# Attention matrix by rank-64 factors: Gram matrix times value weights, per-head products in two column halves, and a new step order

**Trace summary.** The page is one execution under the profiler, slowest core; times in us unless marked ns, Lnnn a source line. Parts: engine busy times, 40 slices in busy tenths (PEclk is TensorE's granted clock), DMA queues, the critical chain, the costliest instruction groups (busy, mean ns, idle before and its releaser), DMA issues.

```text
span 409.0 us, 9190 instructions
## 1 busy us (share of the span) xinstructions
PE 393.0 (96%) x2818; PEld 364.1 (89%) x2818; DVE 355.8 (87%) x969; ACT 242.2 (59%) x569; POOL 115.3 (28%) x271
## 2 busy tenths in 40 slices
PE   4999999999999999999999999999999999999856
PEld 3888899999999999999999999999999999999745
DVE  6477898989898889998988998989888999898996
ACT  4656665666556656665565566655655666556342
POOL 4034122333332223333322233333222333331100
PEclk9999999999999999999999999999999999999998
DMA  8940000000000000000000000000000000000000
GB/s 222 315 136 0 2 2 14 15 13 13 13 13 13 5 8 13 13 13 13 13 13 12 1 13 13 13 13 13 13 13 0 13 13 13 13 13 14 14 15 26
DMA packets 11358, 11.19 MB, mean 27 GB/s; under 512 B 761, under 2 KB 10962, under 8 KB 11346
## 3 DMA queue, kind: packets, MB, share of 16 engines
q1 hardware_dynamic: 11346, 11.04, 9.0%
HBM read 6.84 MB, written 4.19 MB: 27 GB/s over the span
## 4 chain that ended last, share of the span: by engine, by line
PE 89%; DVE 5%; POOL 1%; DMA 1%; ACT 1%; issue 1%; SPq 0%; POOLq 0%
PE ps_m L842 27%; PE ps_h L892 9%; PE ps_gb L828 7%; PE ps_gb L831 7%; PE ps_gb L827 7%; PE ps_h L884 5%; PE ps_x L777 3%; PE ps_m L811 3%; PE ps_up L875 2%; PE ps_up L872 2%; PE ps_gate L872 2%; PE ps_up L871 2%; PE ps_gate L875 2%; PE ps_gate L871 2%; PE ps_x L852 2%; PE ps_x L775 2%
## 5 line engine op out<-in xcount | busy, mean ns | idle before, releaser
L370 ACT COPY GB<-ps_gb 128x512 f32<-128x512 f32 x128 | 75.1, 587 | 102.1 <-PE ps_gb L831 101.7
L842 PE MATMUL ps_m<-GB,A_T 128*128 128x128 f32 x1024 | 135.3, 276 | 0.1
L842 PEld LDWEIGHTS ps_m<-GB,A_T 128*128 128x128 f32 x1024 | 127.5, 191 | 7.0 <-ACT GB L370 5.4
L295 POOL TENSOR_TENSOR var<-mv,eps 128x2 f32<-128x2 f32 x64 | 28.0, 438 | 262.5 <-DVE mv L462 262.5
L827 PE MATMUL ps_gb<-B_hi,G_hi 128*128 128x512 f32 x128 | 61.0, 477 | 0.0
L831 PE MATMUL ps_gb<-B_hi,G_lo 128*128 128x512 f32 x128 | 50.9, 398 | 0.0
L828 PE MATMUL ps_gb<-B_lo,G_hi 128*128 128x512 f32 x128 | 50.9, 397 | 0.0
L892 PE MATMUL ps_h<-wd_T,hz_T 128*128 128x128 f32 x372 | 48.1, 280 | 1.2 <-ACT hz_T L388 1.2
L892 PEld LDWEIGHTS ps_h<-wd_T,hz_T 128*128 128x128 f32 x372 | 45.2, 196 | 1.7 <-ACT hz_T L388 1.7
L298 POOL TENSOR_TENSOR rstd<-var,half 128x2 f32<-128x2 f32 x64 | 44.6, 697 | 5.0
L544 DVE TENSOR_TENSOR h<-ps_up,silu 128x352 f32<-128x352 f32 x62 | 32.5, 524 | 15.0 <-ACT silu L404 14.3
(11 more groups left out here) (149 smaller groups left out, 765.6 us busy)
## 6 DMA issues: line engine op xcount, KB each, us to landing
out_dram<-x_all SPq DMA_DIRECT2D x31, 128.0 KB, 1.7
x_all<-in_L_attn_x_dram SPq DMA_DIRECT2D x1, 3840.0 KB, 16.4
wq_in<-in_L_attn_Wq_dram SPq DMA_DIRECT2D x1, 512.0 KB, 3.7
wk_in<-in_L_attn_Wk_dram SPq DMA_DIRECT2D x1, 512.0 KB, 4.7
wv_in<-in_L_attn_Wv_dram SPq DMA_DIRECT2D x1, 512.0 KB, 6.9
wo_in<-in_L_attn_Wo_dram SPq DMA_DIRECT2D x2, 256.0 KB, 7.7
x_all<-in_L_attn_x_dram SPq DMA_DIRECT2D x2, 128.0 KB, 5.8
ffn_in<-in_L_ffn_w_down_dram SPq DMA_DIRECT2D x1, 176.0 KB, 6.8
```

Of the source, the lines that this page charges most:

```text
L370: nc.scalar.copy(GB[:, c, :], ps_gb[c % 2][:, :]).then_inc(s_gbs, 1)
L842: mm = nc.tensor.matmul(ps_m[:, M_], A_T[:, 4 * c + k, :], GB[:, c, k * D:(k + 1) * D], start=first, stop=last)
```

**Timings so far.**

- time, median of 3 runs: 412.27 us
- profiled execution, span: 409.0 us
- TensorE matmul (PE) busy: 393.0 us, 96%
- TensorE weight load (PEld) busy: 364.1 us, 89%
- VectorE (DVE) busy: 355.8 us, 87%
- ScalarE (ACT) busy: 242.2 us, 59%
- GpSimd (POOL) busy: 115.3 us, 28%
- chain that ended last: PE 89%, DVE 5%
- granted TensorE clock: full speed but for the last slice

**Computes.**

```python
q, k, v = (x @ Wq + bq), (x @ Wk + bk), (x @ Wv + bv)      # x is layernormed; reshaped to (b, l, 16, 64)
scores = einsum('blhd,bmhd->bhlm', q, k) * scale            # no softmax
out = einsum('bhlm,bmhd->blhd', scores, v).reshape(b, l, 1024) @ Wo + bo
x = x + out
n = layernorm(x)
h = silu(fp4(n) @ fp4(w_gate).T) * (fp4(n) @ fp4(w_up).T)   # fp4: blocks of 16, scale = max/6
x = x + fp4(h) @ fp4(w_down).T
```

**Patch.** B_h is no longer formed. The value weights are kept as one 128 x 1024 matrix in high and low parts, and per sequence TensorE forms GV = G Wv in two groups of 512 columns. For each head it then forms R_h = (G Wv_h)ᵀ A_hᵀ, 64 x 128, in float32: the stationary operand is the head's 64 columns of GV, and even heads go to PSUM partitions 0 to 63, odd heads to 64 to 127, so that two heads fill a 128 x 128 block. M is the sum of eight products of such a block with the matching 128 rows of Wo. ScalarE copies two groups of GV and two groups of R. The order of the steps of TensorE, ScalarE and VectorE is new; the first layernorm runs two sequences ahead instead of one; sequences 1 to 3 are loaded before Wo; the setup centres Wv by a product with a constant matrix in place of transposes and of the B_h products; the loop of each engine ends two steps earlier and those two are unrolled.

```diff
-        wkv_T = [sb(f"w{n}_T", [P, NP, P]) for n in "kv"]
+        w_last = sb("w_last", [P, 2, NP])
+
+
+        wk_T = sb("wk_T", [P, NP, P])
         wq_T = sb("wq_T", [P, H, P])
-        wo_in = sb("wo_in", [P, H, D])
+        wo_in = sb("wo_in", [P, NP, D])
         A_T = sb("A_T", [P, H, P])
-        B_hi = sb("B_hi", [P, H * D], F32R)
-        B_lo = sb("B_lo", [P, H * D], F32R)
+        centre = sb("centre", [P, P])
+        last_row = sb("last_row", [1, P])
+        bv_row = sb("bv_row", [1, HD])
+        wv_hi = sb("wv_hi", [P, HD], F32R)
+        wv_lo = sb("wv_lo", [P, HD], F32R)
...
-        GB = sb("GB", [P, NC, 512])
+        GV = sb("GV", [P, HD])
+        R_T = sb("R_T", [P, NP, P])
...
-            def gb_copy(i, c):
-                after(act, s_gbp, i, NC, c + 1)
-                nc.scalar.copy(GB[:, c, :], ps_gb[c % 2][:, :]).then_inc(s_gbs, 1)
+            def gv_copy(i, c):
+                after(act, s_gvp, i, 2, c + 1)
+                nc.scalar.copy(GV[:, 512 * c:512 * c + 512], ps_gb[c][:, :]).then_inc(s_gvs, 1)
+
+            def r_copy(i, c):
+                after(act, s_rp, i, 2, c + 1)
+                nc.scalar.copy(R_T[:, 4 * c:4 * c + 4, :].rearrange("p a b -> p (a b)"),
+                               ps_gb[c][:, :]).then_inc(s_rs, 1)
 
...
             def step(i, s):
                 X, U, V = i - 1, i - 2, i - 3
-                if have(i):
-                    gb_copy(i, 0)
-                if have(U):
-                    xz_high_part(U)
                 if have(V):
                     h_square(V)
                 if have(i):
-                    gb_copy(i, 1)
+                    gv_copy(i, 0)
+                    gv_copy(i, 1)
+                if have(U):
+                    xz_high_part(U)
                 if isinstance(i, int) and i == 2:
                     ffn_copies()
                 if have(i):
-                    gb_copy(i, 2)
+                    r_copy(i, 0)
+                    r_copy(i, 1)
                 if have(X):
 
                     after(act, s_sh2, X)
+                    ln_apply(lambda t: seq(X, t * D, D), lambda t: xn[:, t * D:(t + 1) * D], rstd2, shift2, s_xn)
                 if have(U):
                     silu_of(U, 0)
-                if have(X):
-                    ln_apply(lambda t: seq(X, t * D, D), lambda t: xn[:, t * D:(t + 1) * D], rstd2, shift2, s_xn)
-                if have(i):
-                    gb_copy(i, 3)
-                if have(i + 1):
-
-                    after(act, s_sh1, i + 1)
-                if have(U):
-                    silu_of(U, 1)
-                if have(i + 1):
-                    ln1_apply(i + 1, 1 - s)
-                if have(V) and not have(i):
-                    hT_copies(V, ps_h)
+                if have(i + 2):
+
+                    after(act, s_sh1, i + 2)
+                    after(act, s_gram, i)
+                    ln1_apply(i + 2, s)
                 if have(X):
                     after(act, s_xy, X)
                     nc.scalar.activation(xsq[:, :], xy[:, :], ACT.Square, scale=C2_ROOT).then_inc(s_xsq, 1)
-                if have(V) and have(i):
+                if have(U):
+                    silu_of(U, 1)
+                if have(V):
                     hT_copies(V, ps_h)
                 if have(i + 1):
                     gram_copies(i + 1, 1 - s)
...
             def step(i, s):
                 X, U, V, W = i - 1, i - 2, i - 3, i - 4
-                if isinstance(i, int) and i < 2:
-                    dve.wait_ge((s_x1in, s_xrest)[i], 16)
                 if have(X):
                     ln_stats(X, stat2, s_st2)
+                if have(V):
+                    after(dve, s_hsq, V)
+                    q_u(hsq[:, :], hy[:, :], hu[:, :], s_hq)
+                if have(X):
 
                     after(dve, s_st2, X, T)
                 if have(W):
                     output(W)
                 if have(X):
                     ln_aggr(stat2, mv2, s_mv2)
+                if have(V):
+                    q_q(hsq[:, :], hu[:, :], hq[:, :], s_hq, V)
                 if have(U):
                     xz_low_part(U)
-                if have(i + 1):
-                    ln_stats(i + 1, stat1, s_st1)
-
-                    after(dve, s_st1, i + 1, T)
                 if have(V):
-                    after(dve, s_hsq, V)
-                    q_u(hsq[:, :], hy[:, :], hu[:, :], s_hq)
-                if have(i + 1):
-                    ln_aggr(stat1, mv1, s_mv1)
+                    q_z(hsc, hq[:, :], hz[:, :], HW, s_hq, s_hz, V)
+                if isinstance(i, int) and i == X_FIRST - 2:
+                    dve.wait_ge(s_xrest, 16)
+                if have(i + 2):
+                    ln_stats(i + 2, stat1, s_st1)
                 if isinstance(i, int) and i < 3:
                     (ffn_quantise_1, ffn_quantise_2, ffn_low_parts)[i]()
-                if have(V):
-                    q_q(hsq[:, :], hu[:, :], hq[:, :], s_hq, V)
-                if have(U):
-                    h_product(U, 0)
-                if have(V):
-                    q_z(hsc, hq[:, :], hz[:, :], HW, s_hq, s_hz, V)
+                if have(i + 2):
+
+                    after(dve, s_st1, i + 2, T)
+                    after(dve, s_var1, i + 1, 2)
                 if have(X):
                     after(dve, s_xn, X, T)
                     q_max(xsc, xn[:, :], s_xq)
+                if have(i + 2):
+                    ln_aggr(stat1, mv1, s_mv1)
+                if have(X):
                     q_scale(xsc, s_xq, X)
+                if have(U):
+                    h_product(U, 0)
+                if have(X):
                     q_recip(xsc, s_xq, X)
-                if have(U):
-                    h_product(U, 1)
-                if have(X):
-                    q_div(xsc, xn[:, :], xy[:, :], XW, s_xq, s_xy, X)
-                if have(U):
-                    after(dve, s_h, U, T)
-                    q_max(hsc, h[:, :], s_hq)
-                if have(X):
-                    after(dve, s_xsq, X)
-                    q_u(xsq[:, :], xy[:, :], xu[:, :], s_xq)
-                if have(U):
-                    q_scale(hsc, s_hq, U)
                 if have(i):
                     after(dve, s_mp, i)
                     nc.vector.tensor_tensor(M_sb[:, :], ps_m[:, M_], bo_row[:, :], ALU.add).then_inc(s_ms, 1)
                 if have(X):
+                    q_div(xsc, xn[:, :], xy[:, :], XW, s_xq, s_xy, X)
+                if have(U):
+                    h_product(U, 1)
+                if have(X):
+                    after(dve, s_xsq, X)
+                    q_u(xsq[:, :], xy[:, :], xu[:, :], s_xq)
+                if have(i):
+
+                    after(dve, s_o, i)
+                    nc.vector.tensor_tensor(seq(i), ps_m[:, O_], seq(i), ALU.add).then_inc(s_x1, 1)
+                if have(X):
                     q_q(xsq[:, :], xu[:, :], xq[:, :], s_xq, X)
-                if have(U):
-                    q_recip(hsc, s_hq, U)
+                if have(i):
+
+                    after(dve, s_x1, i)
+                if have(U):
+                    after(dve, s_h, U, T)
+                    q_max(hsc, h[:, :], s_hq)
                 if have(X):
                     q_z(xsc, xq[:, :], xz[:, :], XW, s_xq, s_xz, X)
+                if have(U):
+                    q_scale(hsc, s_hq, U)
                 if have(i + 1):
                     gram_low_part(i + 1)
-                if have(i):
-
-                    after(dve, s_o, i)
-                    nc.vector.tensor_tensor(seq(i), ps_m[:, O_], seq(i), ALU.add).then_inc(s_x1, 1)
+                if have(U):
+                    q_recip(hsc, s_hq, U)
                 if isinstance(i, int) and i == 1:
                     ffn_quantise_3()
-                if have(i):
-
-                    after(dve, s_x1, i)
                 if have(U):
                     q_div(hsc, h[:, :], hy[:, :], HW, s_hq, s_hy, U)
 
...
+            def wv_centred(c):
+
+                cols = slice(512 * c, 512 * c + 512)
+                nc.tensor.matmul(ps_gb[c][:, :], centre[:, :], wqkv_in[2][:, cols], start=True, stop=False)
+                nc.tensor.matmul(ps_gb[c][:, :], last_row[:, :], bv_row[:, cols], start=False,
+                                 stop=True).then_inc(s_wvp, 1)
 
...
-            def gb(i, c):
+            def gv(i, c):
 
                 if c == 0:
                     after(pe, s_ghi, i)
-                if c < 2:
-                    after(pe, s_gbs, i - 1, NC, c + 3)
-                else:
-                    after(pe, s_gbs, i, NC, c - 1)
+                after(pe, s_rs, i - 1, 2, c + 1)
                 if isinstance(i, int) and i == 0:
 
-                    pe.wait_ge(s_blo, c + 1)
+                    pe.wait_ge(s_wvlo, c + 1)
                 cols = slice(512 * c, 512 * c + 512)
-                nc.tensor.matmul(ps_gb[c % 2][:, :], G_hi[:, :], B_hi[:, cols], start=True, stop=False)
```

(146 more changed lines are left out.)

65 lines of the change are left out of this document (28 added, 37 removed).

**After the run.** The kernel now needs 19.1% more time.

The changed kernel takes 491.16 us (489.32 to 492.55, four runs), the kernel before 412.15 us in the same comparison: ratio 1.191, interval 1.187 to 1.195. The change costs 79 us.

A forecast was written before the change was run, and what follows sets the result against it. TensorE bounded the kernel; the bound was to move to VectorE (10.3 us), giving a 10.6 us step. Saving 0.83 us over some 31 steps, 26 us, plus about 1 us of setup gave 385 us, between 374 and 401.

The forecast's parts named there:

- The bound moves to VectorE: Steady step: TensorE's work falls to 9.9 us, below VectorE's unchanged 10.3 us, so VectorE sets the step.
- a step of 10.6 us: Steady part: VectorE's 10.3 us plus small semaphore gaps and a wait at the step's start.
- VectorE's sum: VectorE's work in a steady step: 10.3 us, unchanged by the change.
- A wait at the step's start for the square on ScalarE: Start of each step: a wait counted with small semaphore gaps in the 10.6 us step; no separate size given.
- TensorE's step of 9.9 us: TensorE's work per steady step after the change: 11.43 - 6.4 + 1.56 + 1.66 + 1.66 us.
- 1.66 or 3.3 us: The 32 head-product instructions: 3.3 us one after the other, half if even and odd heads run side by side.
- The three groups forecast at 1.56, 1.66 and 1.66 us: TensorE per step: two 512-column groups 1.56 us, head sum of 16 instructions 1.66 us, overlapped head products 1.66 us.
- The rest of the step: TensorE's step outside the changed products: 11.43 us less 6.4 us for the old products, taken as unchanged.
- The gain of 27 us: Whole kernel: 0.83 us in each of some 31 full steps, 26 us, plus about 1 us from the setup.
- the 1.5 us that the prediction took off TensorE's step: Steady part: TensorE's step was to fall from 11.43 us to 9.9 us.
- the 1 us forecast for the setup: Setup: without the products that form B, about 1 us saved.
- The way in which the time was to end on the other side: Head products' halves do not overlap: TensorE's step 11.6 us, with waits near 417 us; chance about one in eight.

**Why the prediction was wrong.**

**The main cause.** The change made the kernel slower because the new order of VectorE's and ScalarE's instructions closes a loop VectorE, GpSimd, ScalarE, VectorE of 14.12 us, with both layernorms' rstd computations on GpSimd in series, while a step took 11.65 us before. The aggregation of layernorm 1 (its mean and variance) was put behind the wait for xn, the normalised x of layernorm 2, which needs the first rstd. Before, it stood ahead of that wait, and its GpSimd burst began 2.02 us after the other's; now it begins 4.44 us after it. What needs the second rstd stood behind it already in the old list: xsq, the square in the rounding of xn, came behind xa, layernorm 1's normalised x, there too, and the second silu behind the same wait for the shift. With the burst late they hold up h, hy (h divided by its block scales) and, one step on, the next aggregation of layernorm 2, which now also stands behind the square of hy and behind hu, the rounding step that reads it. In 100 us VectorE waits 10.9 us for xn and 14.3 us for the silu; before the change it waited for xn not at all and for the silu 3.1 us. With the new products and the new TensorE order kept, and VectorE and ScalarE in the old order with M's copy placed ahead of h's second half, the kernel took 404.9 us against 410.9 us before. So the factor form is not the cause; the order of the two engines costs 86 us of the changed kernel's 491 us.

**"The bound moves to VectorE", a step of 10.6 us: this step failed.** It compared sums of work, TensorE 9.9 us and VectorE 10.3 us, and took for granted that the engines would still run ahead of each other. VectorE's sum was near the truth: it is busy 71.3 of 100 us in a 14.13 us step, 10.1 us of work. But each engine runs its list in order, and a period is also bounded by the longest path that returns to its own start. What was measured in place of 10.6 us is 14.13 us, the length of such a path. The diff showed it: in the old list the aggregation of layernorm 1 came three steps of work behind layernorm 2's (the low part of xz, the statistics, hu), none of which needs an rstd. The prediction names no path through GpSimd, which was 28% busy. That low share says nothing of its latency: a burst is 2.7 us from 200.17 to 202.84 us, and ScalarE's xn waits 1.14 us and xa 1.95 us for the two.

**A wait at the step's start for the square on ScalarE: right, but not all of it.** VectorE waits 0.46 us for hsq, and hu behind it takes 0.81 us to the next start. Both stand ahead of the aggregation of layernorm 2 in the new list, on the loop; hu stood behind it before.

**TensorE's step of 9.9 us: the mechanism was right, the size too small.** In the kernel of 404.9 us, where TensorE is busy 95.6 of 100 us, the step is 11.27 us. In it TensorE sits idle for 0.48 us ahead of the down product; from start to start this costs 0.66 us (the four Gram products ahead of it take 1.10 us to the next start, 0.44 us before the change). That leaves 10.6 us.

The halves do run side by side. The head products start in pairs 7 ns apart, a pair every 109 ns, where single float32 instructions of the head sum in the whole array start 112 ns apart. Over the block with its two ends it is 59 ns an instruction, so the 32 take 1.90 us and not 1.66 or 3.3 us. The Trainium skill, "TensorEngine Tiling (Array Packing)", Theoretical Speedup, states up to 2 times for a dimension of 64; the trace gives about 2 inside the block and 104 / 59 = 1.8 with its ends.

The three groups forecast at 1.56, 1.66 and 1.66 us took 1.48, 1.71 and 1.89 us, 0.2 us more in all. The rest of the step was to take 11.43 - 6.4 = 5.0 us. It took 5.1 us before the change (the step of before is 11.65 us and not the 11.43 us counted from 35 copies in a window of 100 us, and the products that went took 6.55 us of it) and 5.5 us after it: the xz transposes take 0.31 us to the next start and not 0.14, the two gate and up groups 1.06 and 1.04 us and not 0.97, the down product behind the wait 1.36 us and not 1.26. On both sides of the 64-column block 0.20 us pass from the last start to the next, where 0.03 us pass behind the same transposes before the change and behind the head sum. The same page, Key Properties, says that a change of tiling mode drains the array; these gaps agree with it, but no run took them apart.

**The gain of 27 us.** It could not be had by the factor form alone: of the 1.5 us that the prediction took off TensorE's step, 1.0 us was real (11.65 to 10.6 us), and in the best kernel run here the step is 0.38 us shorter. In 31 steps that is some 12 us, but the time fell by 6 us. Ahead of the first copy of M this kernel is 0.8 us quicker than the one before, near the 1 us forecast for the setup. Behind the last copy it needs 31.3 us against 26.1, and part of that end runs at TensorE's lower clock level, 1.2 GHz: the granted clock is 0.51 of full speed from 384 to 394 us, after a stretch of 12 us in which TensorE was busy for 7.0. The forecast had nothing for the end of the kernel.

**The way in which the time was to end on the other side** was halves that do not overlap, and 417 us. The halves overlapped; the time was 74 us beyond that, by a path that the prediction does not list.

**What single placements cost in the changed kernel of 491.2 us.** With the aggregation of layernorm 1 (and its statistics) moved ahead of the wait for xn, the kernel took 457.3 us; with VectorE's two 704-column rounding steps moved away from GpSimd's first burst, 465.0 us. Both silus moved ahead of the waits for the two shifts, with h's first product ahead of the wait for xn, gave 467.3 us; xsq, behind xa, still held VectorE up. These overlap and do not add up, and no run combined them in the changed order.

**What is open.** Whether the remaining 0.48 us wait for ScalarE's copy of hz_T can be filled, and how near to VectorE's 10.3 us the new products could come in a better order, was not tried. No run moved hu back behind the aggregation of layernorm 2 alone, and none took apart the longer end of the kernel.

**What to carry to other kernels.**

When a diff reorders the instruction lists of several engines, sum up the work of each engine, and then walk the waits round one full step: a value that leaves an in-order engine and comes back to it, through an engine that looks idle, can set a period that no busy share shows. Put an instruction that starts a slow side trip (here the aggregation for an rstd) ahead of every wait that depends on another side trip, and as late as possible what only consumes its result. A new order of one engine has to be fitted to the orders of the others: the old lists of VectorE and ScalarE with the new list of TensorE were 39 us slower than before until the copy of M was moved ahead of h's second product.

**What the hardware showed that was not expected.**

GpSimd instructions on 128 x 2 elements are slowed by what VectorE runs beside them. The power took 0.69 us where it began beside the short statistics (with the two 704-column rounding steps moved behind them) and 1.40 us where it began 0.03 us after VectorE's 704-column hz (0.88 us, both inputs in SBUF). VectorE's timeline of the changed kernel beside that power, which began at 215.28 us:

```profile
214.13 0.86 DVE L511 SCALAR_TENSOR_TENSOR hq<-hsq,hu 128x704 f32<-128x704 bf16 x1
214.91 0.42 DVE L621 TENSOR_TENSOR xz_lo<-ps_x,xz_hi 128x256 fp32r<-128x256 f32 x1
215.25 0.88 DVE L516 TENSOR_TENSOR hz<-hq,hsc 128x704 f32<-128x704 f32 x1
```

The addition at 214.30 us ended at 215.05 us, just behind hq's end at 214.99; with hq moved away from it, it took 0.20 us. The Trainium skill, "GPSIMD Engine Reference", Key points, says that GpSimd shares its SBUF interfaces with VectorE and contends with VectorE instructions that have two SBUF inputs; the 0.20 and 0.69 us without these instructions beside it, against 0.75 and 1.40 us with them, agree with it. A power that began 0.11 us before hq instead of behind its start kept 0.69 us, so as far as these rows show a GpSimd instruction is held at its start, and one already begun is not.

Two 64-column halves of the array overlapped for float32 products with 64 stationary columns and 128 moving ones: two started 7 ns apart every 109 ns, where one product instruction in the whole array started every 112 ns. Entering and leaving such a block took 0.20 us from start to start on each side.
